# Pair products in a ring of eight, the first norm's moments one group ahead, and the loop written out

## What was changed

The ring of pair products gets eight places. In each iteration GpSimd forms the pair products 0, 1 and 2 of group `t + 2` at the iteration's end; at iteration 0 those of group 1 come at its beginning, before the folds 5 to 7. The first norm of group `t + 2` is done in iteration `t`: its moments on VectorE in front of `router_max`, its power on GpSimd in front of `second_exp`, its scaled copy on ScalarE behind `router`. The hardware loop over the iterations 1 and 2 is written out on all engines.

```diff
+KR = H // HS
+EARLY = 3
-        kv = sb("kv", [P, RING, HS, CB * NPAIR])
+        kv = sb("kv", [P, KR, HS, CB * NPAIR])
...
-            with nc.sync.Fori(1, G - 1) as g:        # the same on each engine
+            for g in range(1, G - 1):
...
@@ scalar: iteration
                     high(n, 2)
-                    if nxt:
-                        norm1(t + 1)
                     high(n, 3)
...
                     router(t)
+                    if t + 2 < G:
+                        norm1(t + 2)
                     gelu(t, 0)
...
@@ vector
             def norm1(n):
+                after(dve, shift1, n)
                 norm(n, st1, mo1, moments1)
...
                 if tail:
-                    if prev and nxt:
-                        norm1(t + 1)
                     attend(t, 6)
...
                     finish(n, 0)
                 if tail:
+                    if t + 2 < G:
+                        norm1(t + 2)
                     router_max(t)
...
             iteration(-1, False, False, True)
+            dve.wait_ge(x_in, 16)
             iteration(0, False, True, True)
-            dve.wait_ge(x_in, 16)
...
@@ gpsimd
             def rstd_1(n):
+                after(pool, xn_ok, n * GB)
                 rstd(n, mo1, rs1, sh1, moments1, rstd1, shift1)
...
-                after(pool, y_ok, g * H + (s - RING + 1) * HS)
+                after(pool, y_ok, g * H + (s - KR + 1) * HS)
...
-                if tail and nxt:
-                    if prev:
-                        rstd_1(t + 1)
-                    pairs(t + 1, 0)
+                if tail and nxt and not prev:
+                    for s in range(EARLY):
+                        pairs(t + 1, s)
                 if prev:
                     low(n, 0)
                     low(n, 1)
...
                     folds(t, 7)
-                    if nxt:
-                        pairs(t + 1, 1)
                 if prev:
                     for e in range(2, LOW_POOL):
                         low(n, e)
-                if nxt:
+                if nxt and not tail:
                     pairs(t + 1, 2)
...
                     pairs(t + 1, 5)
                 if tail:
+                    if t + 2 < G:
+                        rstd_1(t + 2)
                     second_exp(t)
                     pair_exp(t)
...
                     folds(t + 1, 4)
+                if tail and t + 2 < G:
+                    for s in range(EARLY):
+                        pairs(t + 2, s)
```

More of the change, by code:

```diff
@@ L294, in convolve @@
                     after(pe, z_ok, g * H + h - 1)
-                    yp, k = y_ps[h % 2], kv[:, s % RING, hh, :]
+                    yp, k = y_ps[h % 2], kv[:, s % KR, hh, :]
                     n = GB * NPAIR
@@ L480, in _ @@
             iteration(0, False, True, True)
-            with nc.tensor.Fori(1, G - 1) as t:
+            for t in range(1, G - 1):
                 iteration(t, True, True, True)
@@ L582, in _ @@
             iteration(0, False, True, True)
-            with nc.scalar.Fori(1, G - 1) as t:
+            for t in range(1, G - 1):
                 iteration(t, True, True, True)
@@ L872, in _ @@
             dve.wait_ge(x1_in, 16)
-            dve.wait_ge(shift1, 1)
             norm1(1)
@@ L877, in _ @@
             iteration(-1, False, False, True)
+            dve.wait_ge(x_in, 16)
             iteration(0, False, True, True)
-            dve.wait_ge(x_in, 16)
-            with nc.vector.Fori(1, G - 1) as t:
+            for t in range(1, G - 1):
                 iteration(t, True, True, True)
@@ L914, in pairs @@
                 far = bass.AP(tensor=k.tensor, offset=k.offset, ap=[*k.ap[:2], [1, ND], [1, DH]])
-                dst = kv[:, s % RING].rearrange("p h (c d i) -> p (h c) d i", d=ND, i=DH)
+                dst = kv[:, s % KR].rearrange("p h (c d i) -> p (h c) d i", d=ND, i=DH)
                 nc.gpsimd.tensor_tensor(dst, near, far, ALU.mult).then_inc(kv_ok, 1)
@@ L1013, in _ @@
                            allow_small_or_imprecise_dtypes=True)
-            pool.wait_ge(xn_ok, GB)
             rstd_1(1)
@@ L1017, in _ @@
             iteration(0, False, True, True)
-            with nc.gpsimd.Fori(1, G - 1) as t:
+            for t in range(1, G - 1):
                 iteration(t, True, True, True)
```

## What the kernel has to compute

```python
def attention(k, v, q, ssm_kernel, D, head_dim):          # k = v = ctx, q = layernorm(x)
    kv = jnp.einsum('bhil,bhjl->bijhl', k_, v_)           # products of pairs of a head's 8 rows
    y = irfft(rfft(kv, 2 * L) * rfft(ssm_kernel, 2 * L))[..., :L]   # causal convolution
    out = y + kv * D[None, None, None, :, None]
    out = jnp.einsum('bijhl,bhil->bjhl', out, q_)
    return out                                            # (B, H * head_dim, L)

def ffn(x, w_gate, W1, b1, W2, b2):                       # 8 experts, 2 per token
    topk_w, topk_idx = jax.lax.top_k(softmax(x @ w_gate), 2)
    topk_w = softmax(topk_w)
    combine = sum(one_hot(topk_idx, 8) * topk_w[..., None], axis=1)
    for e in range(8):
        out = out + combine[:, e:e+1] * (gelu(x @ W1[e] + b1[e]) @ W2[e] + b2[e])

x = x + attention(ctx, ctx, layernorm(x), ssm_kernel, D, 8)     # x: (16, 128, 256), float32
x = x + ffn(layernorm(x), w_gate, W1, b1, W2, b2)
```

## Where the time went without the edit

| | |
|---|---|
| time, median of 3 runs | 228.75 us (228.71 to 229.86) |
| profiled execution, its own time | 228.85 us |
| its span in the trace | 227.1 us |
| TensorE busy | 190.6 us, 84% |
| VectorE busy | 186.6 us, 82% |
| ScalarE busy | 84.6 us, 37% |
| GpSimd busy | 130.4 us, 57% |
| chain that ended last, shares | VectorE 40%, TensorE 35%, issue 12%, GpSimd 4%, ScalarE 4% |

### Its profile

One profiled execution on the slowest core, in us unless ns is written; L12 is line 12 of the kernel. 1 busy time (PEld: TensorE's weight loads), 2 busy tenths in 40 slices (PEclk: granted clock), 3 DMA queues, 4 the chain that ended last, 5 costly groups with the idle time before them and its releaser, 6 DMA issues.

```text
span 227.1 us, 3527 instructions
## 1 busy us (share of the span) xinstructions
PE 190.6 (84%) x1056; PEld 156.4 (69%) x1056; DVE 186.6 (82%) x470; ACT 84.6 (37%) x156; POOL 130.4 (57%) x153
## 2 busy tenths in 40 slices
PE   0098667583899889999999699999999689999995
PEld 0065445352777667989878479899786578988885
DVE  5899999899768999997699999995999893445631
ACT  2180703050035357270334373802434427247500
POOL 6886887698464399854434888651557730117100
PEclk9999999958579999999999999999999999999999
DMA  5999110020000200000033000000100000020001
GB/s 201 352 373 359 59 56 14 3 71 0 0 0 0 71 1 3 0 0 15 12 87 121 0 0 0 0 0 23 63 9 0 0 1 22 4 69 3 0 26 66
DMA packets 9964, 11.84 MB, mean 52 GB/s; under 512 B 1120, under 2 KB 8416, under 8 KB 9952
## 3 DMA queue, kind: packets, MB, share of 16 engines
q1 hardware_dynamic: 9424, 11.16, 14.7%
q10 hardware_dynamic: 528, 0.52, 0.7%
HBM read 9.59 MB, written 2.10 MB: 51 GB/s over the span
## 4 chain that ended last, share of the span: by engine, by line
DVE 40%; PE 35%; issue 12%; POOL 4%; ACT 4%; DMA 2%; DVEq 1%; ACTq 0%; POOLq 0%
DVE z L656 9%; DVE z L639 5%; DVE st L609 5%; PE m_ps L272 5%; PE y_ps L297 4%; DVE z L646 4%; PE m_ps L273 4%; PE m_ps L274 4%; DVE hw L762 4%; ACT xn L504 2%; PE y_ps L298 2%; DVE x_sb L676 2%; PE ob_ps L328 2%; DMA x_sb<-x 2%; PE tr_ps L388 2%
## 5 line engine op out<-in xcount | busy, mean ns | idle before, releaser
L297 PE MATMUL y_ps<-kv,toep 128*128 128x320 f32 x128 | 50.9, 482 | 12.0 <-DVE z L646 11.1
L656 DVE TENSOR_TENSOR z<-z 128x512 f32<-128x512 f32 x64 | 51.7, 812 | 0.1
L916 POOL TENSOR_TENSOR kv<-kx 128x640 f32<-128x640 f32 x32 | 40.5, 1270 | 0.0
L923 POOL TENSOR_TENSOR z<-z 128x128 f32<-128x128 f32 x32 | 19.9, 621 | 32.1 <-DVE z L656 32.1
L297 PEld LDWEIGHTS y_ps<-kv,toep 128*128 128x128 f32 x128 | 22.0, 203 | 18.4 <-issue 10.6
L298 PEld LDWEIGHTS y_ps<-kv,toep 128*128 128x128 f32 x128 | 26.1, 204 | 11.6 <-issue 2.4
L531 ACT CAST hh<-hw 128x512 fp32r<-128x512 f32 x32 | 19.6, 628 | 36.1 <-DVE hw L762 36.1
L639 DVE TENSOR_TENSOR z<-y_ps,qx 128x320 f32<-128x320 f32 x64 | 30.7, 480 | 1.5 <-PE y_ps L298 1.3
L298 PE MATMUL y_ps<-kv,toep 128*128 128x160 f32 x128 | 29.6, 315 | 0.0
L525 ACT ACTIVATE hg<-m_ps,b_sb 128x512 f32<-128x512 f32 x32 | 21.9, 698 | 19.8 <-PE m_ps L274 19.6
L762 DVE TENSOR_TENSOR hw<-hg,ob_ps 128x512 f32<-128x512 f32 x32 | 21.1, 679 | 7.6 <-PE ob_ps L328 5.8
(11 more groups left out here) (120 smaller groups left out, 413.8 us busy)
## 6 DMA issues: line engine op xcount, KB each, us to landing
kx<-k SPq DMA_DIRECT2D x8, 384.0 KB, 3.1
toep<-ssm SPq DMA_DIRECT2D x4, 512.0 KB, 8.6
out<-x_sb SPq DMA_DIRECT2D x16, 128.0 KB, 1.7
x_sb<-x SPq DMA_DIRECT2D x1, 1024.0 KB, 12.5
hw<-w SPq DMA_DIRECT2D x2, 512.0 KB, 11.0
hg<-w SPq DMA_DIRECT2D x1, 1024.0 KB, 5.4
x_sb<-x ACTq DMA_DIRECT2D x1, 512.0 KB, 3.9
x_sb<-x SPq DMA_DIRECT2D x1, 512.0 KB, 7.3
```

Source lines behind the costliest of these rows:

```text
L297: nc.tensor.matmul(yp[:, 0:2 * n], toep[:, h, 0:P], k, start=True, stop=False)
L656: nc.vector.tensor_tensor(zz[:, :, 0:n], zz[:, :, 0:n], zz[:, :, n:2 * n], ALU.add).then_inc((fold1, fold2)[k], 1)
L916: nc.gpsimd.tensor_tensor(dst, near, far, ALU.mult).then_inc(kv_ok, 1)
```

## Expected

VectorE was taken as the limit at the start of iterations 1 and 2, TensorE's idle time as winnable: 228.75 - 2.1 + 0.4 + 0.4 = 227.45 us, with a little more idle time won 227.3 us, range 225.0 to 229.3.

## On the chip

Run time stayed within half a per cent, up by 0.35%.

The kernel after took 230.06 us, the median of 20 runs (229.32 to 231.05); the kernel before, run beside it, took 229.63 us, the median of 20 runs. The ratio is 1.0035 with a 95% interval of 1.0019 to 1.0051: slower by 0.8 us, with an interval of 0.4 to 1.2 us. The profiled execution of after is one of the longer ones (230.78 us), that of before one of the shortest (228.85 us), so their spans differ by 2.0 us, more than the medians do.

What follows compares the result with a forecast made beforehand.

Steps and rivals of the forecast that it cites:

- The gain in the iterations 1 and 2: Start of iterations 1 and 2: TensorE's idle time for VectorE, 2.7 us together, less 0.6 us, leaves 2.1 us won.
- stretched folds: Iterations 1 and 2: VectorE's folds beside three back-to-back pair products may stretch; 0.6 us taken back, half a pair product.
- GpSimd had some slack there; I charge 0.4 us: Iteration 0: all three pair products come before the last three folds; GpSimd's slack was to leave a 0.4 us cost.
- the idle time before the transposes: TensorE's idling before the transposes: a little of it won as well, taking the sum from 227.45 to 227.3 us.
- I charge 0.4 us for both routers: Routers at t = 0 and 1: moved moments hide in VectorE's logits waits, perhaps finishing late at t = 0; 0.4 us cost.
- That the written-out loop does nothing measurable: Loop over iterations 1 and 2: unrolling changes nothing measurable, since a norm's steps take as long inside as outside.
- The strongest way to slower: Iteration 0: transposes 2.5 us late, router 1 us later, 1.5 us of gain lost; about 231 us; chance of slower 0.16.

## Review

### Why the prediction was wrong

It forecast 227.3 us, 1.45 us under the 228.75 us that three runs of the kernel before had given, with a range of 225.0 to 229.3. Measured were 230.06 us, beside 229.63 us for the kernel before in 20 runs each: slower by 0.8 us (ratio 1.0035, 1.0019 to 1.0051). So 0.9 of the 2.8 us between forecast and measurement lie in the base, as the median of its three runs is 0.9 us under that of the 20; the rest is the change, which lost time where it was to win some. The kernel is slower because iteration 0, which the change loads with work for later groups, loses more than the iterations 1 and 2 gain: 1.6 us by the pair products in front of the folds and 1.2 us by the norm in front of the router, against a gain of 2.2 us. By the traces that is 1.58 + 1.18 - 2.21 = +0.55 us, inside the measured interval of 0.4 to 1.2 us.

- **The gain in the iterations 1 and 2 came out in the size forecast for it, but not from the sum behind it.** That sum was 1.37 us of TensorE's waits for VectorE in each of the two, 2.7 us, less 0.6 us for stretched folds, so 2.1 us. From VectorE's reading of the router's logits in iteration 0 to that in iteration 2 the kernel took 93.51 us before, 91.30 us after, and 91.24 to 91.37 us in three variants of after that keep the change there, so the gain is 2.1 to 2.3 us. At the start of iteration 1 TensorE's waits for VectorE did shrink, from 1.37 us to 0.25 us. But a wait of 1.04 us for GpSimd's last fold stands in their place, 0.8 us more than the wait ahead of the same transposes before (0.24 us, for ScalarE): three pair products of 4.31 us together and two small products of 3.00 us now lie on GpSimd ahead of those folds. This leaves 0.3 us of the 1.37 us. The two windows from router to router (length, then TensorE's busy time, first before, then the kernel after without group 2's norm) put TensorE's idle time at 4.13 and 2.87 us:

```profile
61.89:155.40 93.51, 89.38 (x516) 74.93 (x517) 84.26 (x228) 39.92 (x76) 58.10 (x68) 0.98 0.07 20
...
64.22:155.46 91.24, 88.37 (x516) 74.78 (x517) 84.55 (x216) 38.12 (x72) 58.17 (x66) 0.98 0.07 21
```

  So 1.3 us of the gain are idle time of TensorE. Up to 0.3 us may be the written-out loop's (93.20 us with it alone), and what the rest is made of was not tested. That the size agreed is in part luck.

- **The step that failed most: "GpSimd had some slack there; I charge 0.4 us" for the pair products of iteration 0.** It cost 1.6 us: three pair products on GpSimd, instead of one, now come before the folds that the attention's transposes on TensorE wait for. The order alone, put into the kernel before, made it 1.8 us slower (1.0077, 1.0053 to 1.0101) and let the second norm's moments start at 44.28 us; with the old order put back in the kernel after, whose start is the same, they started at 42.69 us. The ring of eight is in both, so it is not the cause. Putting the order back won 1.9 us against the kernel after. The rows of before allowed the right sum: two products of 1.26 us were moved ahead, 2.5 us, and GpSimd's idle times before the folds they passed were 0.36 and 0.76 us, which leaves 1.4 us; so the slack was there, but less than half of what was needed. The three products then took 4.30 us together where one took 1.25 us, 0.5 us more than three times that, and GpSimd's folds behind them 0.3 us less than before, which gives the 1.6 us. TensorE waited for the last fold in both kernels, 1.71 us before and 2.90 us after, so the delay went through to it: its transposes began at 42.18 instead of 39.91 us, 1.6 us more than the 0.7 us by which the kernel after was late already. The forecast also counted on winning a little, 0.15 us, of the idle time before the transposes; over the whole span that wait grew from 3.5 to 6.8 us.

- **The folds beside the pair products did stretch.** A VectorE fold of 256 columns that started 0.3 us into a pair product of 1.25 us took 1.22 us, in both kernels, and 0.41 us where GpSimd was idle:

```profile
19.37 0.41 DVE L656 TENSOR_TENSOR z<-z 128x256 f32<-128x256 f32 x1
```

  The Trainium skill, SBUF — State Buffer, section "SBUF: two separate sides", says that VectorE, in an operation with two SBUF inputs, and GpSimd, in one that reads SBUF, lock a shared pair of ports for a whole instruction and that the other one blocks meanwhile. The 1.22 us come near that: the rest of the pair product and the fold behind it would be 0.94 + 0.41 = 1.35 us.

- **The second step that failed: "I charge 0.4 us for both routers".** The moments were to hide in VectorE's waits for the logits, and I took the sum of these waits, 7.8 us in four, and the longest, 3.3 us, for cover. The longest belongs to iteration 3, where nothing is moved. In iteration 0, where the norm of group 2 went, the wait was 1.07 us, and the moments take 2.32 us (63.72 to 66.04): the router came 1.18 us later. Without that norm (group 2 then took group 1's normalised input) the stage from the second norm's moments to the router fell from 21.14 to 19.95 us, and the time from a ratio of 1.0035 to 0.9991. In iteration 1, with a wait of 1.76 us, the same stage went from 17.00 to 17.49 us, a loss of 0.5 us that the gain of 2.2 us already contains. So the two routers cost 1.7 us by the trace where 0.4 us were charged.

- **ScalarE was left out of the sum.** The scaled copy of 2.08 us came between the router's exponential and the table load for gelu. Before, that load ran at 62.90 us, in ScalarE's wait for TensorE, and gelu followed at 67.00 us; after, the first gelu waited for the copy and the load, and TensorE 0.81 us for gelu. That it is no further term is read from the trace and not from a run of its own: right behind, TensorE waited another 0.22 us for the router's weights, so without the 0.81 us it would have waited for the router instead. The Trainium skill, ScalarE: Activation LUTs, section "What ACT_TABLE_LOAD costs", gives about 1283 ns for a load, and a drain of about 1380 ns with it; the load in the trace took 1.28 us, which agrees, but gelu began 0.01 us behind its end (69.77 + 1.28 to 71.06), so no drain is seen there.

- **That the written-out loop does nothing measurable held:** alone it gave a ratio of 0.9999 (0.9974 to 1.0024).

- **No further cost is needed for the sum.** With both costs of iteration 0 taken away (products 1 and 2 back behind the folds, group 2's first norm left out), the time was 1.95 us under the kernel before (0.9915, 0.9879 to 0.9952), about the gain of the iterations 1 and 2. The 2.0 us between the two profiled spans are more than the 0.8 us of the ratio, because that execution of after was 0.7 us later at 30 us, and its transposes ran at the lower clock (granted 0.50) and cost 0.7 us more, which the two other profiled executions with the same order of pair products did not show.

- **The strongest way to slower was named rightly,** iteration 0 with its transposes and its router both later, but it was taken for the rare case, with a chance of 0.16 for slower, and its sizes (2.5 and 1 us) stood there without a count of GpSimd's idle time or of the wait of that one iteration.

### What to carry to other kernels

When work is moved an iteration ahead, the first iteration gets it without losing any, and there the pipeline is not yet full: between the second norm's moments and the router TensorE was busy for 12.2 of 20.0 us in iteration 0 of the kernel before, and for 16.9 of 17.0 us in iteration 1. Price such a move by the waits of that iteration, not by the sum or the longest of a wait over the whole span. Work moved ahead of something that another engine waits for costs about its length less the engine's own idle time in that stretch (here 2.5 - 1.1 = 1.4 of 1.6 us), so count those gaps. A move that clears one engine's wait is worth only the distance to the next engine's: here VectorE's work left, and TensorE then waited 1.04 us for GpSimd.

### What the runs showed of the hardware that was not expected

After the same wait, TensorE ran the same transposes at either clock. The windows of the kernel after and of the kernel without group 2's norm, 42.00 to 44.20 us (busy us by engine, granted clock, DMA share, GB/s), the first with a granted clock of 0.50 (1.2 of 2.4 GHz), after a wait of 2.90 us:

```profile
42.00:44.20 2.20, 2.02 (x9) 2.02 (x10) 0.70 (x2) 0.00 (x0) 0.12 (x1) 0.50 0.03 7
```

and the second with 1.00, after a wait of 2.89 us:

```profile
42.00:44.20 2.20, 1.95 (x13) 1.78 (x14) 1.25 (x2) 0.00 (x0) 0.20 (x1) 1.00 0.03 7
```

The transposes took 1.97 us and 1.09 us, and the second norm's moments started at 44.90 and 44.27 us. From the start of the transposes to that of the moments it is 2.72 and 2.02 us, so 0.7 us of a difference between two profiled executions can come from whether the clock falls there; what decides that stays open.

The start has a step of its own. The first convolution takes 1.27 us in both kernels. The second one in the kernel before, TensorE:

```profile
14.61 0.70 PE L297 MATMUL y_ps<-kv,toep 128*128 128x320 f32 x2
15.15 0.43 PE L298 MATMUL y_ps<-kv,toep 128*128 128x160 f32 x2
```

and the same one in the kernel after:

```profile
14.46 1.27 PE L299 MATMUL y_ps<-kv,toep 128*128 128x320 f32 x2
15.53 0.74 PE L300 MATMUL y_ps<-kv,toep 128*128 128x160 f32 x2
```

The same work took nearly twice as long, though the granted clock reads 1.00 in both stretches. The two longer times, 1.27 and 0.74 us, are those that convolutions of the same shape took at 43.94 and 45.00 us of that execution, where the granted clock was 0.50. VectorE's product behind the second convolution starts at 16.31 instead of 15.62 us, and that is the 0.7 us by which the kernel after is later at 30 us.

Of the other kernels the one with only the loop written out shows the short form, at least in part, and the four others the long one, among them one with the loop of before. All five with the long form have the ring of eight, and both with the short form the ring of four, so single profiles cannot tell whether the ring or chance sets it. The times speak for chance: if the ring cost 0.7 us, the costs and the gain above would add up to a ratio of 1.0054 for the kernel after and of 0.9986 for the one with the products put back, and both lie outside what was measured (up to 1.0051 and 0.9974); without it all five measured intervals hold the sums. The times of the kernel before also lie in groups about 0.8 us apart (near 228.7, 229.6 and 230.4 us), which such steps would explain; that they do was not tried, and what sets the short or the long form stays open.
